# Sharing each layer norm between ScalarE and VectorE in a four-sublayer transformer kernel, with a new order of all steps

## The chip, the cores and the metric

One core of a Trainium2 chip runs the whole program in one launch. Its engines work side by side, each through a list of its own: TensorE (PE; PEld is its weight load), VectorE (DVE), ScalarE (ACT), GpSimd (POOL), and SyncE (SP), which here only starts transfers. The metric is the device time of the launch in microseconds. All times without a unit are microseconds.

## The reference

The input x has 4 batches of 256 tokens with 128 channels. Four sublayers follow each other, each as `x = x + f(layernorm(x))`:

```python
x = x + xcond0(_layernorm(x), ctx, ctx, tau, delta)   # 16 heads of 8, 64 context tokens
x = x + ffn0(_layernorm(x))                           # gate of 16 experts, best 2, and a shared one
x = x + xcond1(_layernorm(x), ctx, ctx, tau, delta)
x = x + ffn1(_layernorm(x))                           # 8 experts, each takes its 65 best tokens
def _layernorm(x, eps=1e-05):
    m = mean(x, -1); v = var(x, -1)
    return (x - m) / sqrt(v + eps)
```

ffn0 computes all 16 experts for each token and weighs them. In ffn1 each expert picks the 65 tokens of a batch that score highest for it, runs two matrices of 128x512 and 512x128 with a gelu between them, and the results are added back at the tokens' places. There are 16 layer norms of 256x128 in all: sublayers s = 0 to 3, batches b = 0 to 3.

## The kernel before, in words

A batch lies as two tiles of 128 tokens (q = 0, 1; QT = 2), tokens on partitions. Every piece of work is a small function with the sublayer or layer, the batch and often a PSUM bank as arguments, such as `(exp, 0, 2, 1, 3)`: layer 0, batch 2, quarter 1, bank 3. Each engine has a list of such steps written out by hand, which it goes through strictly in order: GpSimd from line 481, ScalarE from 654, VectorE from 942, TensorE from 1281. Between engines there are semaphores alone. An engine whose next step waits holds everything behind it. There are eight PSUM banks; `claim` (982) makes TensorE wait, before it writes a bank, until the bank's last reader is done, and so the bank numbers in the lists set waits too.

A layer norm goes through five steps on four engines:
- `stats(s, b)` (742, VectorE): mean and variance of both tiles.
- `root(s, b)` (432, GpSimd): four small instructions, lines 437 to 440, to 1/sqrt(v + eps) and the shift, for both tiles at once.
- `normalise(s, b)` (528, ScalarE): two activations, one for each tile, each raises `xn_ready[b]` by one.
- `turn_x(s, b)` (1011, TensorE): transposes both tiles.
- `xnT_copy(s, b)` (539, ScalarE): copies them out of PSUM.

The readers of xn besides turn_x are `residual_base` (442, odd sublayers: x plus xn), `part_cast` (606) and the next `root`, which may not overwrite before the old values were used.

An attention of layer l and batch b: `project_q` and `q_copy`; `scores` (1046, four banks); `score_max` (767, VectorE, two reductions of 1.2 each at line 774, and in layer 0 four small operations that split the maximum in three parts, 782 to 785; in layer 1 GpSimd does that in `split_max`, 457); `turn_max`, `nmT_copy`; `scores_T` and `less_max` (again four banks); four `exp` (557, ScalarE); `values`, `att_u_copy`, `turn_values`; `normalise_att` (787, VectorE); `turn_att`, `attT_copy`, `project_out`, `residual`.

ffn0: `gate`, `gate_logits`, `gate_tanh`, `route` (817, nine small VectorE instructions) and `turn_weights` give the weights, which SP stores and spreads by DMA. `up0(n)` with n = 0 to 35 (nine a batch; 0, 9, 18, 27 are the first of each), `tanh0(n)`, `gate_up0(n)` (839, VectorE), `weigh0` (473, GpSimd, one for each of eight pairs of experts), and nine `down0(b, i)`, then `residual(1, b)`.

ffn1 goes by halves f of two batches: `router`, `router_softmax`, `router_exp`, `router_scores`, `turn_scores`, then `choose_first`, seven `choose_round` and `choose_end` (873 to 904), a serial chain on VectorE that finds the 65 best tokens. `turn_slots`, `slotT_copy`, `make_onehot` and `gather` collect them; the slots also go by SP to DRAM and back as spread rows, for `gate_slots` (922). Then eight `up1`, `gelu`, `down1`, five `turn_y` and `scatter` and `finish`. `keep_warm(n, bank)` (989) is n matmuls on zeros.

Of the kernel before, what the change touches and what calls it, by code (L numbers as in the profile page):

```python
# [79 lines left out]
def build(nc, x, ctxT, wT, cols, rows, slots, wg, wu, wd, wds, w1, w2, out):  # L80
# [8 lines left out]
    with ExitStack() as ctx:  # L89
# [6 lines left out]
        def sems(name, n=B):  # L96
            return [sem(f"{name}{i}") for i in range(n)]
# [291 lines left out]
        def _(pool):  # L389
# [52 lines left out]
            def residual_base(s, b):  # L442
# [10 lines left out]
                else:  # L453
                    pool.wait_ge(xn_ready[b], QT * (s + 1))
# [944 lines left out]
```

## Time and profile before

| What | Value |
|---|---|
| Time, median of 2 runs (lowest, highest) | 183.85 (181.84, 185.87) |
| Profiled execution: time / its span | 181.6 / 179.8 |
| Granted TensorE clock, mean | 0.989 |
| DMA | 15.54 MB, 86 GB/s |
| Largest group of TensorE by time | line 1171 (up0), 21.8 and 19.0 |
| Largest of VectorE | line 774 (maxima), 16 reductions, 18.8 |
| ScalarE's normalisation, line 531 | 32 activations, 14.0 |

The span is the time from the first to the last instruction; the time is measured around it. In the rows, `PE ps L1171 x4` is four records of line 1171 (a float32 matmul leaves two records). `x2 | 14.0, 484 | 5.2 <-POOL` in a group reads: how often, busy time and mean duration in ns, idle time of the engine just before, and what ended it. In a timeline a row has start, duration, engine, line, operation, output and inputs, count, and in brackets the idle time before it with its releaser.

### The profile page before, as it was taken

Reading aid. Unit: us, or ns where it says so; the run is one execution under the profiler, and the core shown is the slowest. Engines: PE = TensorE matmul, PEld = TensorE weight load, DVE = VectorE, ACT = ScalarE, POOL = GpSimd, SP = SyncE. Lnnn points to the kernel's source line nnn. Section 1 sums busy time; section 2 is a strip of 40 time slices with the busy share of each in tenths; the row PEclk is TensorE's granted clock in tenths of the full one; section 3 lists DMA queues with packets and bytes.
Section 4 is the critical chain, followed back from the end, with each engine's and each line's share of the span. In section 5 each row is a group of like instructions: output and inputs, shape, how many; then the busy total and the mean of one; then the engine's idle time right before and its main releaser. Section 6 shows DMA issues by size and latency. Waiting matters only on the chain.

```text
span 179.8 us, 4175 instructions
## 1 busy us (share of the span) xinstructions
PE 166.7 (93%) x1436; PEld 132.0 (73%) x1436; DVE 123.6 (69%) x364; ACT 101.9 (57%) x271; POOL 67.4 (37%) x154
## 2 busy tenths in 40 slices
PE   7996699999999999999999998598989999999994
PEld 2564465576889887877778984364889898899993
DVE  4679868449998958839858339999927898633031
ACT  3496365596470442493372754534789883287810
POOL 6898000233298873755554883200230140000000
PEclk9999999999999999999999999969999999999999
DMA  5999500000434362330000000240310044230001
GB/s 168 324 439 430 251 0 5 0 5 5 128 109 135 108 158 79 107 130 0 4 0 2 4 0 0 93 152 4 86 39 0 4 136 106 70 112 0 0 4 58
DMA packets 12615, 15.54 MB, mean 86 GB/s; under 512 B 1713, under 2 KB 11825, under 8 KB 12338
## 3 DMA queue, kind: packets, MB, share of 16 engines
q1 hardware_dynamic: 12160, 14.88, 24.6%
q10 hardware_dynamic: 434, 0.38, 0.7%
q8 instruction: 12, 0.20, 0.5%
q14 instruction: 9, 0.07, 0.1%
HBM read 14.62 MB, written 0.64 MB: 85 GB/s over the span
## 4 chain that ended last, share of the span: by engine, by line
PE 62%; DVE 23%; issue 7%; DMA 3%; SPq 2%; ACT 1%; DVEq 0%; ACTq 0%
PE ps L1171 13%; PE ps L1186 7%; PE ps L1240 5%; PE ps L1059 4%; PE ps L1251 4%; PE ps L1273 4%; DVE rows L886 3%; DVE smax L774 3%; PE ps L1086 3%; DVE m L885 3%; PE ps L995 3%; SPq L380 2%; PE ps L1110 2%; PE ps L1025 2%; PE ps L1122 2%
## 5 line engine op out<-in xcount | busy, mean ns | idle before, releaser
L598 ACT ACTIVATE sg<-ps 128x256 f32<-128x256 f32 (+1 forms) x36 | 13.7, 382 | 16.1 <-PE ps L1171 14.6
L774 DVE TENSOR_REDUCE smax<-ps 128x16 f32<-128x1024 f32 x16 | 18.8, 1219 | 5.1 <-PE ps L1062 4.8
L563 ACT ACTIVATE probs_wide<-ps 128x512 f32<-128x512 f32 x32 | 17.0, 606 | 9.1 <-PE ps L1097 9.1
L1171 PE MATMUL ps<-xnT,wg_sb 128*128 128x256 f32 x72 | 21.8, 391 | 0.0
L649 ACT ACTIVATE wg_sb<-ps,cols_sb 128x130 f32<-128x130 f32 x64 | 18.1, 377 | 2.8 <-PE ps L1240 2.0
L1171 PE MATMUL ps<-xnT,wu_sb 128*128 128x256 f32 x64 | 19.0, 379 | 0.0
L1186 PE MATMUL ps<-wd_sb,hid 128*128 128x128 f32 x144 | 18.9, 278 | 0.0
L846 DVE SCALAR_TENSOR_TENSOR sg<-sg,ps 128x256 f32<-128x256 f32 x32 | 13.3, 415 | 7.4 <-ACT sg L598 7.0
L437 POOL TENSOR_SCALAR veps<-mv 128x2 f32<-128x2 f32 x16 | 3.6, 224 | 39.3 <-DVE mv L751 38.5
L1186 PEld LDWEIGHTS ps<-wd_sb,hid 128*128 128x128 f32 x144 | 17.5, 192 | 0.8 <-POOL hid L479 0.3
L1251 PE MATMUL ps<-wg_sb,w_sb 128*128 128x130 f32 x128 | 17.0, 278 | 0.6 <-ACT wg_sb L649 0.6
L531 ACT ACTIVATE xn<-xs,shift,rstd 128x128 f32<-128x128 f32 x32 | 14.0, 484 | 5.2 <-POOL shift L440 5.1
L1240 PE MATMUL ps<-xsel,w_sb 128*128 128x130 f32 x128 | 16.5, 278 | 0.3 <-ACT wg_sb L649 0.3
L1251 PEld LDWEIGHTS ps<-wg_sb,w_sb 128*128 128x128 f32 x128 | 15.4, 191 | 1.3 <-ACT wg_sb L649 0.9
L1240 PEld LDWEIGHTS ps<-xsel,w_sb 128*128 128x128 f32 x128 | 15.1, 191 | 1.0 <-ACT wg_sb L649 0.4
L847 DVE SCALAR_TENSOR_TENSOR hid<-sg,ps 128x256 f32<-128x256 f32 x32 | 13.5, 421 | 1.1
L479 POOL TENSOR_TENSOR hid<-hid,gated_wide 128x256 f32<-128x256 f32 x16 | 11.5, 727 | 6.6 <-DVE hid L847 6.5
L1171 PEld LDWEIGHTS ps<-xnT,wg_sb 128*128 128x128 f32 x72 | 11.9, 190 | 2.3 <-issue 0.8
L1171 PEld LDWEIGHTS ps<-xnT,wu_sb 128*128 128x128 f32 x64 | 12.2, 190 | 1.6
L479 POOL TENSOR_TENSOR hid<-hid,wb 128x256 f32<-128x256 f32 x16 | 11.3, 727 | 3.6 <-DVE hid L847 3.4
L439 POOL TENSOR_TENSOR rstd<-veps,mhalf 128x2 f32<-128x2 f32 x16 | 11.5, 719 | 0.0
L1086 PE MATMUL ps<-q,k_blk 32*128 32x256 f32 x128 | 10.1, 433 | 1.2 <-ACT q L547 0.7
(149 smaller groups left out, 322.7 us busy)
## 6 DMA issues: line engine op xcount, KB each, us to landing
w_sb<-in_w SPq DMA_DIRECT2D x2, 2048.0 KB, 13.5
wb<-wgt_rows SPq DMA_DIRECT2D x16, 128.0 KB, 2.9
gated_wide<-wgt_rows SPq DMA_DIRECT2D x16, 128.0 KB, 3.0
wg_sb<-in_wg SPq DMA_DIRECT2D x1, 576.0 KB, 5.9
gated_wide<-score_rows SPq DMA_DIRECT2D x4, 130.0 KB
hid<-slot_rows SPq DMA_DIRECT2D x8, 65.0 KB
probs_wide<-score_rows SPq DMA_DIRECT2D x4, 130.0 KB
xs<-in_x SPq DMA_DIRECT2D x4, 128.0 KB, 4.3
```

The costliest lines, as they stand in the source:

```text
L479: pool.tensor_tensor(h, h, wb[b % 2][:, c, :], ALU.mult).then_inc(hid0_ready, 1)
L531: act.activation(xn[b][:, q, :], xs[b][:, q, :], ACT.Identity, bias=shift[b][:, q:q + 1], scale=rstd[b][:, q:q + 1]).then_inc(xn_ready[b], 1)
L563: act.activation(probs[n % 2][:, 2 * r:2 * r + 2, :], ps[:, bank, :].rearrange("p (j s) -> p j s", j=2), ACT.Exp, scale=ISQ).then_inc(prob ...
L598: act.activation(sg[n % NG0][rows_in], ps[rows_in, bank, 0:S], ACT.Tanh, scale=0.5).then_inc(th0_ready, 1)
L649: ins = act.activation(hid1[e % 2][:, j, :], src, ACT.Gelu, bias=cols_sb[:, C_B1 + NJ * e + j:C_B1 + NJ * e + j + 1])
L774: dve.tensor_reduce(smax[n % 2][:, 0, qt], src, AX.X, ALU.max, negate=True).then_inc(max_read, 1)
L847: dve.scalar_tensor_tensor(hid0[b // BH][:, c, b % BH], g[:], 0.5, ps[:, bank, S:2 * S], ALU.mult, ALU.mult).then_inc(gu_ready, 1)
L1086: pe.matmul(ps[:, bank + r, i * S:(i + 1) * S], k_blk[l][rows_of(r), b, 2 * i:2 * i + 2].rearrange("p e k -> p (e k)"), q32[b][rows_of(r)] ...
L1171: ins = pe.matmul(ps[:, bank, k * S:(k + 1) * S], w[:, e, :].rearrange("d e i -> d (e i)"), xnT[b][:], start=True, stop=True)
L1186: ins = pe.matmul(ps[:, bank, q * D:(q + 1) * D], hid0[b // BH][:, c, b % BH, q * P:(q + 1) * P], wd_sb[:, c, :], start=(i == 0 and q == 0 ...
L1240: ins = pe.matmul(ps[:, banks[j // 2], (j % 2) * BH * CAP:(j % 2 + 1) * BH * CAP], w1_sb[:, e, j * P:(j + 1) * P], xsel[:, e].rearrange("p ...
L1251: ins = pe.matmul(ps[:, bank, 0:BH * CAP], w2_sb[:, e, j, :], hid1[e % 2][:, j, :], start=(j == 0), stop=(j == NJ - 1))
```

## The change

Each normalisation is divided. ScalarE keeps the first tile of each batch. The second is done by a new VectorE step, `normalise2(s, b)`, one tensor_scalar with two per-partition operands (times rstd, plus shift), which raises a semaphore of its own, `xn2_ready[b]`. Every reader of both tiles waits for both semaphores. Besides, the order of the steps is another in all four lists, many PSUM banks are others, and the keep_warm matmuls are 31 instead of 28. No other step is added or removed; SP's list is the same. The functions:

```diff
@@ semaphores
         xn_ready = sems("xn_ready")
+        xn2_ready = sems("xn2_ready")
@@ GpSimd, root(s, b)
                 if s:
-                    pool.wait_ge(xn_ready[b], QT * s)
+                    pool.wait_ge(xn_ready[b], s)
+                    pool.wait_ge(xn2_ready[b], s)
@@ GpSimd, residual_base(s, b)
-                    pool.wait_ge(xn_ready[b], QT * (s + 1))
+                    pool.wait_ge(xn_ready[b], s + 1)
+                    pool.wait_ge(xn2_ready[b], s + 1)
@@ ScalarE, normalise(s, b)
                 act.wait_ge(rstd_ready[b], s + 1)
-                for q in range(QT):
-                    act.activation(xn[b][:, q, :], xs[b][:, q, :], ACT.Identity, bias=shift[b][:, q:q + 1],
-                                   scale=rstd[b][:, q:q + 1]).then_inc(xn_ready[b], 1)
+                act.activation(xn[b][:, 0, :], xs[b][:, 0, :], ACT.Identity, bias=shift[b][:, 0:1],
+                               scale=rstd[b][:, 0:1]).then_inc(xn_ready[b], 1)
@@ ScalarE, part_cast(b, i)
-                    act.wait_ge(xn_ready[b], QT * 4)
+                    act.wait_ge(xn_ready[b], 4)
+                    act.wait_ge(xn2_ready[b], 4)
@@ VectorE
+            def normalise2(s, b):
+                dve.wait_ge(rstd_ready[b], s + 1)
+                dve.tensor_scalar(xn[b][:, 1, :], xs[b][:, 1, :], rstd[b][:, 1:2], shift[b][:, 1:2], ALU.mult,
+                                  ALU.add).then_inc(xn2_ready[b], 1)
@@ TensorE, turn_x(s, b)
-                    pe.wait_ge(xn_ready[b], QT * s + q + 1)
+                    pe.wait_ge(xn2_ready[b] if q else xn_ready[b], s + 1)
```

The parts of the new lists that matter most. VectorE, start, the middle of ffn0, and the router of half 0:

```diff
-                (clear,), (stats, 0, 0), (stats, 0, 1), (stats, 0, 2), (delta_parts,), (k_direct, 0, 6),
-                (stats, 0, 3), (score_max, 0, 0, 0), (v_prep, 0, 7), (score_max, 0, 1, 0), (v_prep, 1, 4),
-                (score_max, 0, 2, 4), (score_max, 0, 3, 4), (normalise_att, 0, 0, 7), (normalise_att, 0, 1, 6),
-                (residual, 0, 0, 7), (stats, 1, 0), (normalise_att, 0, 2, 7), (residual, 0, 1, 6), (stats, 1, 1),
+                (clear,), (stats, 0, 0), (stats, 0, 1), (normalise2, 0, 0), (stats, 0, 2), (delta_parts,),
+                (normalise2, 0, 1), (k_direct, 0, 5), (normalise2, 0, 2), (score_max, 0, 0, 0), (stats, 0, 3),
+                (score_max, 0, 1, 0), (normalise2, 0, 3), (v_prep, 0, 7), (v_prep, 1, 4), (score_max, 0, 2, 0),
+                (normalise_att, 0, 0, 5), (score_max, 0, 3, 0), (normalise_att, 0, 1, 5), (residual, 0, 0, 4),
+                (stats, 1, 0), (normalise2, 1, 0), (normalise_att, 0, 2, 7), (residual, 0, 1, 5), (stats, 1, 1),
...
+                (normalise_att, 0, 3, 4), (gate_logits, 1, 5), (stats, 1, 2), (gate_up0, 6, 7), (residual, 0, 3, 4),
+                (stats, 1, 3), (normalise2, 1, 2), (gate_up0, 7, 3), (gate_up0, 8, 2), (normalise2, 1, 3),
...
-                (stats, 3, 1), (residual, 1, 2, 7), (stats, 2, 2), (residual, 1, 3, 5), (stats, 2, 3),
-                (router_softmax, 0, 6), (router_scores, 0), (score_max, 1, 2, 0), (choose_first, 0, 7),
-                (choose_round, 0, 1), (score_max, 1, 3, 0), (choose_round, 0, 2), (choose_round, 0, 3),
+                (gate_up0, 34, 3), (gate_up0, 35, 5), (score_max, 1, 2, 0), (residual, 1, 3, 7), (stats, 2, 3),
+                (router_softmax, 0, 5), (router_scores, 0), (normalise2, 2, 3), (choose_first, 0, 7),
+                (choose_round, 0, 1), (choose_round, 0, 2), (choose_round, 0, 3), (score_max, 1, 3, 4),
+                (choose_round, 0, 4), (choose_round, 0, 5), (normalise_att, 1, 2, 3), (choose_round, 0, 6),
+                (choose_round, 0, 7), (choose_end, 0), (slotT_copy, 0, 6), (make_onehot, 0, 0, 0),
```

TensorE, the attention of layer 0, the stretch ahead of the router, and the steps between turn_scores(1) and turn_slots(1):

```diff
-                (project_q, 0, 2, 6), (turn_x, 0, 3, 7), (turn_max, 0, 0, 5), (project_q, 0, 3, 7),
-                (scores_T, 0, 0, 0), (less_max, 0, 0, 0), (scores, 0, 2, 4), (turn_max, 0, 1, 1), (keep_warm, 3, 2),
-                (scores_T, 0, 1, 0), (less_max, 0, 1, 0), (scores, 0, 3, 4), (turn_max, 0, 2, 1), (values, 0, 0, 2),
+                (turn_max, 0, 0, 5), (scores_T, 0, 0, 0), (less_max, 0, 0, 0), (turn_max, 0, 1, 6),
+                (turn_x, 0, 3, 0), (keep_warm, 2, 7), (scores_T, 0, 1, 4), (less_max, 0, 1, 4), (scores, 0, 2, 0),
+                (values, 0, 0, 5), (values, 0, 1, 7), (project_q, 0, 3, 6), (turn_values, 0, 0, 5),
+                (turn_max, 0, 2, 7), (scores, 0, 3, 0), (scores_T, 0, 2, 4), (less_max, 0, 2, 4),
...
-                (down0, 3, 7, 5), (turn_x, 2, 2, 7), (down0, 3, 8, 5), (project_q, 1, 2, 7), (router, 0, 6),
-                (scores, 1, 2, 0), (keep_warm, 1, 7), (turn_scores, 0, 7), (turn_x, 2, 3, 6), (keep_warm, 1, 5),
+                (up0, 35, 5), (scores, 1, 2, 0), (down0, 3, 2, 7), (down0, 3, 3, 7), (turn_x, 3, 0, 6),
+                (down0, 3, 4, 7), (down0, 3, 5, 7), (down0, 3, 6, 7), (down0, 3, 7, 7), (down0, 3, 8, 7),
+                (turn_max, 1, 2, 6), (router, 0, 5), (scores_T, 1, 2, 0), (less_max, 1, 2, 0), (turn_scores, 0, 7),
+                (turn_x, 2, 3, 6), (keep_warm, 3, 5), (project_q, 1, 3, 6), (keep_warm, 2, 7), (scores, 1, 3, 4),
...
+                (turn_scores, 1, 5), (turn_y, 0, 1, 4), (up1, 0, 4, 7, 3), (scatter, 0, 1, 6, 2), (up1, 0, 5, 5, 4),
+                (up1, 0, 6, 1, 0), (down1, 0, 4, 7), (down1, 0, 5, 5), (up1, 0, 7, 7, 4), (turn_y, 0, 2, 3),
+                (down1, 0, 6, 5), (down1, 0, 7, 7), (turn_y, 0, 3, 5), (scatter, 0, 2, 6, 2), (turn_y, 0, 4, 7),
+                (turn_slots, 1, 4), (scatter, 0, 3, 6, 2), (scatter, 0, 4, 6, 2), (gather, 1, 0, 0, 7),
```

ScalarE, attention of layer 0, and GpSimd, around the last weigh0 steps:

```diff
+                (normalise, 0, 3), (exp, 0, 0, 0, 0), (nmT_copy, 0, 1, 6), (xnT_copy, 0, 3, 0), (exp, 0, 0, 1, 1),
+                (exp, 0, 0, 2, 2), (exp, 0, 0, 3, 3), (exp, 0, 1, 0, 4), (exp, 0, 1, 1, 5), (exp, 0, 1, 2, 6),
...
+                (split_max, 1, 1), (weigh0, 2, 7), (root, 3, 0), (part_less, 0, 0), (part_less, 0, 1),
+                (residual_base, 2, 2), (root, 2, 2), (root, 3, 1), (weigh0, 3, 0), (weigh0, 3, 1), (weigh0, 3, 2),
+                (weigh0, 3, 3), (weigh0, 3, 4), (weigh0, 3, 5), (part_less, 1, 0), (weigh0, 3, 6), (part_less, 1, 1),
+                (weigh0, 3, 7), (split_max, 1, 2), (residual_base, 2, 3), (root, 2, 3), (split_max, 1, 3),
```

## Rows read from the trace of the kernel before

**Rows 1.** The page's part 1, busy time, share of the span and instructions of each engine.

```profile
PE 166.7 (93%) x1436; PEld 132.0 (73%) x1436; DVE 123.6 (69%) x364; ACT 101.9 (57%) x271; POOL 67.4 (37%) x154
```

**Rows 2.** The page's part 4, shares by engine of the chain that ended last.

```profile
PE 62%; DVE 23%; issue 7%; DMA 3%; SPq 2%; ACT 1%; DVEq 0%; ACTq 0%
```

**Rows 3.** Windows: stretch, length, busy PE, PEld, DVE, ACT, POOL with counts, clock, DMA.

```profile
12.20:38.30 26.10, 21.90 (x270) 13.54 (x269) 18.90 (x39) 16.04 (x38) 6.91 (x16) 1.00 0.33 140
38.30:105.90 67.60, 66.83 (x507) 55.33 (x507) 50.12 (x172) 35.71 (x95) 40.91 (x82) 1.00 0.21 65
105.90:124.20 18.30, 15.43 (x164) 9.09 (x163) 16.50 (x46) 8.46 (x19) 4.47 (x14) 0.91 0.19 60
124.20:177.20 53.00, 51.35 (x438) 48.06 (x438) 30.60 (x80) 34.93 (x108) 5.22 (x12) 1.00 0.17 47
...
40.00:56.00 16.00, 15.90 (x108) 13.06 (x108) 14.53 (x59) 9.46 (x29) 9.38 (x20) 1.00 0.24 76
```

**Rows 4.** Groups of lines 531 and 900: count, busy, duration in ns.

```profile
L531 ACT ACTIVATE xn<-xs,shift,rstd 128x128 f32<-128x128 f32 x32 | 14.0, 484 | 5.2 <-POOL shift L440 5.1
...
L900 DVE TENSOR_SCALAR rows<-rows x2: 282/282/282, 121.8 to 149.3; 16x256 f32<-16x256 f32 x2
```

**Rows 5.** Timeline, GpSimd's root of (1,0) and ScalarE's pair behind it.

```profile
34.91 0.22 POOL L437 TENSOR_SCALAR veps<-mv 128x2 f32<-128x2 f32 x1 [17.58 <-DVE mv L751]
...
36.17 0.20 POOL L440 TENSOR_TENSOR shift<-shift,rstd 128x2 f32<-128x2 f32 x1
...
36.45 0.86 ACT L531 ACTIVATE xn<-xs,shift,rstd 128x128 f32<-128x128 f32 x2
```

**Rows 6.** Timeline, VectorE's line 783 twice and GpSimd's additions of line 452.

```profile
14.31 2.77 POOL L452 TENSOR_TENSOR xb<-xs,rows_sb 128x256 f32<-128x256 f32 x4
...
15.11 0.66 DVE L783 TENSOR_TENSOR smax<-smax,nm 128x32 f32<-128x32 f32 x1
...
30.06 0.19 DVE L783 TENSOR_TENSOR smax<-smax,nm 128x32 f32<-128x32 f32 x1
```

**Rows 7.** Timeline of stretch A, from the exponentials of batch 0 to up0(0).

```profile
22.03 2.06 ACT L563 ACTIVATE probs_wide<-ps 128x512 f32<-128x512 f32 x4 [1.52 <-PE ps L1097]
...
22.23 0.71 PE L1059 MATMUL ps<-k_blk,q 32*128 32x256 f32 x8 [0.19 <-issue]
...
30.57 0.36 DVE L796 RECIPROCAL rsum<-ps 128x32 f32<-128x32 f32 x1
...
32.66 0.36 DVE L796 RECIPROCAL rsum<-ps 128x32 f32<-128x32 f32 x1 [1.28 <-PE ps L1122]
...
33.59 0.42 DVE L806 TENSOR_TENSOR xs<-ps,xb 128x256 f32<-128x256 f32 x1
...
37.36 0.36 DVE L796 RECIPROCAL rsum<-ps 128x32 f32<-128x32 f32 x1 [2.54 <-PE ps L1122]
...
38.26 0.89 PE L1171 MATMUL ps<-xnT,wg_sb 128*128 128x256 f32 x3
```

**Rows 8.** Timeline of stretch C, TensorE's scores(1,2) and VectorE.

```profile
106.84 0.71 PE L1059 MATMUL ps<-k_blk,q 32*128 32x256 f32 x8
...
107.89 0.32 PE L1062 MATMUL ps<-dl_rows,ones_rows 32*128 32x256 bf16 x4
...
108.24 2.36 DVE L774 TENSOR_REDUCE smax<-ps 128x16 f32<-128x1024 f32 x2
...
112.71 2.36 DVE L774 TENSOR_REDUCE smax<-ps 128x16 f32<-128x1024 f32 x2 [0.31 <-DVE rows L886]
...
122.84 1.29 DVE L903 TENSOR_TENSOR slot<-rows 16x256 bf16<-16x256 f32 x1
```

**Rows 9.** Timeline of stretch D, VectorE's gate_slots(0,0) and TensorE's turn_slots(1).

```profile
133.77 0.75 DVE L927 SCALAR_TENSOR_TENSOR gated_wide<-hid,cols_sb,gated_wide 104x512 f32<-104x512 bf16 x1 [3.26 <-DMA hid<-slot_rows]
...
151.91 0.20 PE L1214 MATMUL ps<-ident_b,slot 16*128 16x16 bf16 x2 [0.40 <-DVE y_wide L934]
```

**Rows 10.** Chain of waits in stretch D: start, us, what; eight records are one step.

```profile
161.52 1.83 PE ps L1251 x16
```

More of the change, by code:

```diff
@@ new lines, in _ @@
+                (stats, 1, 3), (normalise2, 1, 2), (gate_up0, 7, 3), (gate_up0, 8, 2), (normalise2, 1, 3),
+                (route, 1, 5), (gate_up0, 9, 7), (gate_up0, 10, 4), (gate_up0, 11, 0), (gate_up0, 12, 3),
+                (gate_up0, 13, 2), (gate_up0, 14, 7), (residual, 1, 0, 6), (stats, 2, 0), (gate_logits, 2, 5),
+                (route, 2, 5), (normalise2, 2, 0), (gate_up0, 15, 6), (gate_up0, 16, 4), (gate_up0, 17, 3),
+                (score_max, 1, 0, 0), (gate_up0, 18, 6), (gate_up0, 19, 5), (residual, 1, 1, 7), (stats, 2, 1),
@@ new lines, in _ @@
+                (gate_up0, 20, 6), (gate_up0, 21, 7), (normalise2, 2, 1), (gate_up0, 22, 6), (gate_up0, 23, 5),
+                (gate_up0, 24, 4), (gate_up0, 25, 7), (score_max, 1, 1, 0), (normalise_att, 1, 0, 6),
+                (gate_up0, 26, 7), (gate_up0, 27, 5), (gate_up0, 28, 4), (gate_up0, 29, 7), (residual, 2, 0, 6),
+                (stats, 3, 0), (gate_logits, 3, 7), (route, 3, 7), (normalise2, 3, 0), (normalise_att, 1, 1, 6),
+                (residual, 1, 2, 5), (stats, 2, 2), (residual, 2, 1, 6), (stats, 3, 1), (gate_up0, 30, 5),
@@ new lines, in _ @@
+                (up0, 12, 3), (up0, 13, 2), (turn_weights, 1, 5), (down0, 0, 1, 6), (down0, 0, 2, 6), (up0, 14, 7),
+                (turn_x, 1, 3, 5), (down0, 0, 3, 6), (down0, 0, 4, 6), (down0, 0, 5, 6), (down0, 0, 6, 6),
+                (down0, 0, 7, 6), (down0, 0, 8, 6), (down0, 1, 0, 7), (gate, 2, 5), (up0, 15, 6), (up0, 16, 4),
+                (up0, 17, 3), (turn_weights, 2, 5), (turn_x, 2, 0, 2), (down0, 1, 1, 7), (project_q, 1, 0, 6),
+                (down0, 1, 2, 7), (down0, 1, 3, 7), (down0, 1, 4, 7), (scores, 1, 0, 0), (down0, 1, 5, 7),
@@ new lines, in _ @@
+                (down0, 1, 6, 7), (up0, 18, 6), (up0, 19, 5), (down0, 1, 7, 7), (down0, 1, 8, 7), (up0, 20, 6),
+                (turn_max, 1, 0, 5), (up0, 21, 7), (scores_T, 1, 0, 0), (less_max, 1, 0, 0), (up0, 22, 6),
+                (turn_x, 2, 1, 7), (up0, 23, 5), (project_q, 1, 1, 7), (up0, 24, 4), (up0, 25, 7), (scores, 1, 1, 0),
+                (values, 1, 0, 6), (up0, 26, 7), (turn_values, 1, 0, 6), (up0, 27, 5), (up0, 28, 4),
+                (turn_max, 1, 1, 6), (turn_att, 1, 0, 3), (up0, 29, 7), (scores_T, 1, 1, 0), (less_max, 1, 1, 0),
@@ new lines, in _ @@
+                (keep_warm, 2, 6), (scores_T, 1, 3, 4), (less_max, 1, 3, 4), (turn_att, 1, 2, 3), (keep_warm, 6, 2),
+                (values, 1, 3, 7), (turn_slots, 0, 6), (turn_values, 1, 3, 7), (project_out, 1, 2, 6),
+                (gather, 0, 0, 0, 5), (gather, 0, 0, 1, 4), (turn_att, 1, 3, 7), (up1, 0, 0, 5, 4),
+                (up1, 0, 1, 7, 6), (project_out, 1, 3, 3), (up1, 0, 2, 2, 1), (gather, 0, 1, 0, 3), (down1, 0, 0, 5),
+                (gather, 0, 1, 1, 7), (turn_x, 3, 2, 6), (up1, 0, 3, 4, 0), (turn_x, 3, 3, 2), (down1, 0, 1, 6),
@@ L1333, in _ @@
+                (turn_y, 1, 4, 7), (scatter, 1, 2, 5, 2), (scatter, 1, 3, 5, 2), (scatter, 1, 4, 5, 2),
             ):
```

203 lines of the change are left out of this document (81 added, 122 removed).

## The prediction

> **What bounds the kernel now.** I read four views, coarse to fine. The busy shares [rows 1] show TensorE at 93%, but the list holds 28 matmuls on zeros (line 995), which compute nothing, so "93%" is not 93% useful. The chain of waits [rows 2] agrees: TensorE has 62% of it, VectorE 23%, ScalarE 1%. The engine that the split relieves is the one that hardly stands on the chain.
>
> The windows [rows 3] cut the run where its character changes:
> - A, 12.2 to 38.3: attention of layer 0. TensorE 21.9 of 26.1 busy, part of it zeros; the row maxima of VectorE pace it.
> - B, 38.3 to 105.9: experts of layer 0 and half of layer 1's attention. TensorE 66.8 of 67.6: bound by its work. VectorE has 50.1, but 14.5 of 16.0 in 40 to 56: nearly full there.
> - C, 105.9 to 124.2: router of half 0 and its eight selection rounds, serial on VectorE (16.5 of 18.3). TensorE waits or multiplies zeros.
> - D, 124.2 to 177.2: the last experts. TensorE 51.4 of 53.0.
> A saving counts in A and C by the VectorE chain, in B and D only by TensorE work.
>
> **The change, part by part.** I follow both lists step by step, with durations of this trace. The sum is made against this execution: 181.6 for a span of 179.8, 1.8 around it. Its runs were 181.84 and 185.87, median 183.85, so my base lies at the fast end, 2.25 under the median.
>
> *The split.* One ScalarE activation of 0.48 goes per normalisation, 16 in all, 7.7 of ScalarE time [rows 4]. VectorE gets 16 tensor_scalars of 128x128. The nearest rows are the tensor_scalar of 256 elements a partition, 0.28, above [rows 4], and an uncontended 32-element operation, 0.19, below [rows 6]. I take 0.25, for the per-partition operands: 4.0 on VectorE. A copy of the wait also stands in VectorE's queue, for root on GpSimd: 34.91 to 36.37, 1.46 [rows 5]. In the new order one to four other VectorE steps stand between a stats and its normalise2; (1,0) has none and stands some 1.6, but behind it is only normalise_att(0,2), which in this trace waited 2.5 until 37.36 [rows 7]. ScalarE's pair took 0.86 [rows 5], the halves side by side take the longer, 0.48: the tile is ready 0.4 earlier where nothing else holds it. Where TensorE has other work meanwhile, as it nearly always has in B, this brings nothing.
>
> *Contention.* Beside four GpSimd additions in a row (14.31, 2.77 long), VectorE's small subtraction took 0.66; alone, the same line took 0.19 [rows 6]. So a normalise2 that starts beside such an addition (2.77/4 = 0.7 each) may cost 0.25 + 0.7 = 0.95, and root's end is just when GpSimd starts its next one. At 0.95 each the split costs VectorE 15.2 instead of 4.0. I take the low value, because most normalise2 stand behind other VectorE work and GpSimd has long gaps, and keep the high one as a rival. The Trainium skill (SBUF — State Buffer, Who interferes with whom) says the second SBUF port pair of VectorE is GpSimd's too, locked for a whole instruction, and that tensor_scalar can take it. By that rule the high value is the one to expect wherever the two meet; the trace agrees in its 0.66 row, but no row shows it for a tensor_scalar.
>
> *A.* For it: project_k(1) leaves the path to the first maxima; v_prep of both layers no longer splits the first two maxima; normalise_att(0,0) goes ahead of score_max(0,3), so less is left behind the last maximum: before, both normalise_att and 1.28 of waiting stood there, 30.57 to 33.5 [rows 7]. Against it: the scores of batch 2 used banks 4 to 7 and ran at 22.23, beside the four exponentials of batch 0 (22.03 to 24.09) [rows 7]. Now they write banks 0 to 3, stand behind scores_T(0,1), and must wait for all four of these exponentials, with nmT_copy and xnT_copy mixed in. I place scores(0,2) at 24.3 instead of 22.2, score_max(0,3) ending at 33.5 instead of 30.6, then one normalise_att (0.8), residual(0,0) at 34.4 instead of 33.59. From there to up0(0) the steps are the same. A: +0.5. Bounds: if the exponentials come as early as the order seems to want, residual(0,0) is at 32.2 and up0(0) at 36.3, -2.0; if every normalise2 ahead of the maxima meets an addition, 3 x 0.7 more, +2.6.
>
> *B.* The same 36 up0, 36 down0, gates and attention steps stand before router(0). Added ahead of it: scores(1,2), 106.84 to 108.2 [rows 8], and turn_max: +1.4 of TensorE work. turn_max(1,2) also waits for score_max(1,2) (2.36) behind gate_up0(35) and for split_max behind the last weigh0 on GpSimd, which now has root(3,0), root(3,1), root(2,2) and two part_less before or among weigh0(3,...). I work out that weigh0(3,7) and down0(3,8) end together and take 0.3 of standing; bounds 0 and 1.5. The normalise2 of layer-0 experts: 3 in the nearly full stretch 40 to 56, 3 x 0.25 = 0.75 against 1.5 idle [rows 3], hidden; without that cover they cost 3 x 0.95 - 1.5 = 1.4. gate(3) and route(3) move from 56 to far later, which frees as much. B: +1.7.
>
> *C.* Router to selection: score_max(1,2), 2.36, stood between router_scores and choose_first [rows 8]; it is gone from there. normalise_att(1,2), 0.8, comes in between rounds; normalise2(2,3) stands where choose_first waits for turn_scores anyway (its cover: router_exp, router_scores and turn_scores take about what root takes). score_max(1,3), at 112.71, stays inside the rounds, which end with line 903 at 124.1. C: -2.36 + 0.8 = -1.6; bounds -2.1 (ScalarE's shorter half feeds scores(1,3) sooner) and -0.6 (normalise2 stands a full 1.0).
>
> *D.* The same TensorE steps. After slot(0), VectorE stood 3.26 until the slot rows had landed at 133.77 [rows 9]; both normalise2(3,...) and their wait fall into this gap. On TensorE, before turn_scores(1), there are nine steps of the 0.9 class (up1, down1, scatter; two are 1.83 [rows 10]) where there were eight, and ten instead of eleven between it and turn_slots(1), which already waited 0.40 [rows 9]. The selection chain between the two is unchanged, so up to 0.9 of work no longer covers it. D: +0.4, bounds 0 and 0.9. SP's broadcasts for both halves keep their order and count.
>
> Sum: +0.5 + 1.7 - 1.6 + 0.4 = +1.0, 181.6 + 1.0 = 182.6. Own range of this case: 180.4 to 184.8.
>
> **Rivals.**
> - *A comes out early* (faster side). ScalarE, with half of each normalisation gone, serves exponentials and copies sooner, scores(0,2) isn't late, up0(0) at 36.3. -2.0 + 1.4 - 2.1 + 0 = -2.7: 178.9. For it: TensorE has 4.2 idle in A besides zeros [rows 3]. Against: the bank's last reader is ScalarE's fourth exponential, which the split doesn't shorten.
> - *The port pair* (slower side). Every normalise2 meets a GpSimd operation. It decides if its mean is above about 0.6. From 182.6: three ahead of the maxima of A, 3 x 0.7 = 2.1; 40 to 56, 1.4; the one before choose_first 0.7: 186.8, 3% above the base. For it: the 0.66 row [rows 6]. Against: GpSimd is busy in only 6.9 of the 26.1 of A and 40.9 of the 67.6 of B [rows 3].
> - *The split does nothing* and only the order acts: turn_x needs both halves, and VectorE's half comes last in its queue. Then the exposed ones, (1,0), (2,3) and (3,3), come some 0.3 later: 183.5.
>
> **Chances and range.** Forecast 0.45, early A 0.25, port pair 0.17, no effect 0.13. The likeliest case gives 182.6. Two per cent, 3.6, is about what a measurement of this kernel can tell from no change. Under 178.0 is the far half of the early case and a little of the forecast's error: 0.17. Over 185.2 is most of the port case with a little more: 0.17. Within: 0.66. The range, 178.6 to 186.0, leaves out the ends of these two cases, 0.2 together.
>
> **What would show it.** A: residual(0,0) at 34.4 and up0(0) at 38.8; scores(0,2) released by an exponential. If it starts near 22, my step is wrong. B: router(0) near 108, preceded by a short wait of turn_max. C: router(0) to slot(0) in 16.7 instead of 18.3, no maxima between router_scores and choose_first. D: turn_slots(1) waiting a microsecond, the distance from it to the end unchanged. Split: normalise2 near 0.25; if its mean is 0.6 or more, the port rival is at work. VectorE busy 127.6, ScalarE 94.2. The prediction falls if B has gaps on TensorE over 2 in sum, since its work is otherwise fixed.

## The result

The changed kernel is slower. The profiled execution took 187.45 with a span of 185.7; before it was 181.6 and 179.8. Over all runs the median is 189.11 (11 runs, 184.95 to 189.37) against 181.86 (10 runs of the kernel before, 180.45 to 186.41); the ratio of the undisturbed runs is 1.024, 95% interval 1.019 to 1.030. In some launches of these kernels TensorE has its full clock only from about 13 instead of about 5 on, and scores(0,0) starts at 13.4 to 14.0 instead of 10.1 to 11.0; the ratios and the spans called undisturbed leave these launches out, and I measure below from scores(0,0), where the delay is over. The forecast was 182.6, range 178.6 to 186.0.

The page of the changed kernel, busy shares, TensorE's granted clock in 40 slices, and the shares of the chain:

```profile
PE 168.8 (91%) x1439; PEld 132.6 (71%) x1439; DVE 129.5 (70%) x380; ACT 95.7 (52%) x255; POOL 67.9 (37%) x154
...
PEclk9999558999999999999999999999999999999999
...
PE 56%; DVE 26%; issue 7%; ACT 5%; DMA 2%; POOL 2%; ACTq 1%; POOLq 0%
```

Against [rows 1] VectorE gained 5.9 and ScalarE lost 6.2, as the split should do. Against [rows 2] the chain moved from TensorE (62 to 56) to VectorE and ScalarE. The new thing is the clock row: two slices at half, 18.6 to 27.9.

The four stretches, bounded by the same steps as [rows 3], then the hole in A and the stretch at the low clock:

```profile
12.20:41.80 29.60, 23.88 (x265) 14.99 (x263) 18.94 (x46) 14.91 (x34) 7.45 (x17) 0.83 0.30 129
41.80:112.30 70.50, 68.79 (x532) 55.89 (x533) 55.77 (x181) 32.62 (x87) 42.26 (x86) 1.00 0.21 62
112.30:130.00 17.70, 14.31 (x148) 7.89 (x147) 15.50 (x46) 7.94 (x18) 2.97 (x9) 1.00 0.20 63
130.00:183.00 53.00, 51.02 (x436) 47.83 (x436) 31.41 (x81) 33.31 (x104) 5.97 (x12) 1.00 0.16 47
17.00:19.00 2.00, 0.00 (x0) 0.00 (x0) 2.00 (x2) 0.57 (x2) 1.43 (x5) 0.89 1.00 426
18.57:28.81 10.24, 9.09 (x82) 5.60 (x86) 3.07 (x11) 5.10 (x11) 0.03 (x1) 0.50 0.23 98
```

Every step's start read from the timelines gives this account. A ends at up0(0), B at router(0), C at turn_slots(0), D at the last scatter:

| | before | after | difference | predicted |
|---|---|---|---|---|
| A (start of up0(0)) | 38.26 | 41.80 | +3.5 | +0.5 |
| B | 67.65 | 70.52 | +2.9 | +1.7 |
| C | 18.28 | 17.69 | -0.6 | -1.6 |
| D | 51.93 | 51.96 | 0.0 | +0.4 |
| span | 179.8 | 185.7 | +5.9 | +1.0 |

**A.** TensorE in the timeline of the changed kernel:

```profile
16.23 0.27 PE L1086 MATMUL ps<-ident_b,nm 128*128 128x128 bf16 x2
19.41 2.09 PE L1098 MATMUL ps<-q,k_blk 32*128 32x256 f32 x16 [2.91 <-DVE smax L783]
...
24.04 2.09 PE L1098 MATMUL ps<-q,k_blk 32*128 32x256 f32 x16
...
26.33 1.08 PE L1071 MATMUL ps<-k_blk,q 32*128 32x256 f32 x8
```

Line 1086 is turn_max(0,0), line 1098 scores_T, line 1071 at 26.33 is scores(0,2). TensorE stands 2.91 and, 0.84 before it resumes, its clock falls to 1.2 GHz, from 18.57 to 28.81 (the window at 0.50 above). The eight products of scores_T(0,0), sixteen records, then take 2.09 where the full clock takes 1.15 (below), and scores(0,2) takes two pieces of 1.08. Before the change no such hole was there: turn_x(0,3) stood right ahead of turn_max(0,0) and project_q(0,3) behind it, and the waiting lay in three pieces of 0.96, 0.80 and 0.68 with work between them. In the new order both steps come elsewhere. The matmuls on zeros moved too: seven of 28 stood between scores(0,0) and up0(0), now two of 31.

**C.** VectorE after the change, beside [rows 8]; the line by itself is the first selection round of the kernel before:

```profile
114.92 0.34 DVE L760 TENSOR_SCALAR xn<-xs,rstd,shift 128x128 f32<-128x128 f32 x1 [0.20 <-POOL shift L443]
115.29 0.42 DVE L887 MAX8 m<-ps 16x8 f32<-16x256 f32 x1
...
119.66 2.35 DVE L783 TENSOR_REDUCE smax<-ps 128x16 f32<-128x1024 f32 x2 [0.56 <-DVE rows L895]
...
123.84 0.36 DVE L805 RECIPROCAL rsum<-ps 128x32 f32<-128x32 f32 x1
```

```profile
110.52 0.41 DVE L878 MAX8 m<-ps 16x8 f32<-16x256 f32 x1
```

From router(0) to the first selection round it is now 2.97 and was 4.61: -1.64, not -2.36, since the router scores' way over TensorE, which lay beside the maxima before, now stands bare, with normalise2(2,3) in it. The rounds took 14.72 instead of 13.67: one normalise_att (0.73), and the last maxima waited 0.56 instead of 0.31.

**The split itself.** The 16 normalise2, from the view of tile xn on VectorE:

```profile
L760 DVE TENSOR_SCALAR xn<-xs,rstd,shift x16: 314/344/729, 7.2 to 138.7; 128x128 f32<-128x128 f32 x16
```

Median 0.34, mean 0.41; the longest, 0.73, starts at 78.80 beside a GpSimd multiplication that began at 78.72.

### The profile page after: what moved, and what is told of

It reads as the page before. It is cut to its first block, busy times and chain, and to the rows that moved or that the text cites. A ratio compares the mean times of both kernels' runs of the same rounds, so it can differ in the third digit from the quotient of the medians.

```text
span 185.7 us, 4184 instructions
## 1 busy us (share of the span) xinstructions
PE 168.8 (91%) x1439; PEld 132.6 (71%) x1439; DVE 129.5 (70%) x380; ACT 95.7 (52%) x255; POOL 67.9 (37%) x154
## 4 chain that ended last, share of the span: by engine, by line
PE 56%; DVE 26%; issue 7%; ACT 5%; DMA 2%; POOL 2%; ACTq 1%; POOLq 0%
PE ps L1183 10%; PE ps L1198 7%; PE ps L1252 6%; DVE smax L783 6%; PE ps L1263 5%; PE ps L1071 4%; PE ps L1285 4%; PE ps L1238 3%; DVE rows L895 3%; PE ps L1098 3%; DMA wT_sb<-in_wT 2%; DVE m L894 2%; ACT probs_wide L566 2%; PE ps L1030 2%; PE ps L1037 2%
## 5 line engine op out<-in xcount | busy, mean ns | idle before, releaser
L1098 PE MATMUL ps<-q,k_blk 32*128 32x256 f32 x128 | 11.0, 464 | 3.1 <-DVE smax L783 2.9
L1071 PE MATMUL ps<-k_blk,q 32*128 32x256 f32 x128 | 10.9, 429 | 1.0 <-DVE smax L783 0.6
L1007 PE MATMUL ps<-zeros_b 128*128 128x512 bf16 x31 | 10.4, 469 | 1.0 <-DVE zeros_b L720 1.0
```

The lines of the kernel that those rows point to most:

```text
L1071: pe.matmul(dst[r], q32[b][rows_of(r), at], k_blk[l][rows_of(r), b].rearrange("p e k -> p (e k)"), start=True, stop=False)
L1098: pe.matmul(ps[:, bank + r, i * S:(i + 1) * S], k_blk[l][rows_of(r), b, 2 * i:2 * i + 2].rearrange("p e k -> p (e k)"), q32[b][rows_of(r)] ...
```

## The experiments

"From the first scores" means the distance from scores(0,0) to the last scatter. It is 165.36 before and 171.49 after in the profiled executions. From here on A is counted from scores(0,0) too. This table has each profiled execution, and where in it the clock fell to 1.2 GHz (start and length, from its launch):

| Kernel | A | B | C | D | From the first scores | Clock at 1.2 GHz |
|---|---|---|---|---|---|---|
| before | 27.50 | 67.65 | 18.28 | 51.93 | 165.36 | 117.89, 3.41 (in C) |
| changed | 31.31 | 70.52 | 17.69 | 51.96 | 171.49 | 18.57, 10.24 |
| changed, 11 zeros | 27.99 | 70.57 | 17.69 | 51.96 | 168.20 | none |
| changed, 4 zeros | 27.43 | 70.57 | 17.72 | 51.95 | 167.67 | none |
| changed, again | 29.97 | 70.57 | 17.70 | 51.95 | 170.19 | 19.15, 6.83 |
| changed, 11 zeros, again | 27.83 | 70.57 | 17.69 | 51.96 | 168.05 | none |
| order only | 29.88 | 70.67 | 18.07 | 52.34 | 170.96 | 23.02, 6.83 |
| split only | 28.70 | 68.41 | 18.52 | 51.21 | 166.84 | 20.92, 3.41 |
| order only, 11 zeros | 28.20 | 70.66 | 18.08 | 54.12 | 171.07 | 128.21, 3.41 (in D) |
| 11 zeros, normalise2 twice | 29.90 | 73.26 | 17.71 | 53.43 | 174.30 | 15.74 and 131.79, 3.41 each |
| 11 zeros, scores(1,2) back | 27.77 | 68.98 | 20.07 | 51.97 | 168.78 | none |
| before, additions later | 25.99 | 67.68 | 18.28 | 51.59 | 163.55 | 116.40, 3.41 (in C) |
| the same, again | 25.98 | 67.93 | 18.46 | 51.49 | 163.86 | 118.57, 3.41 (in C) |
| before, additions later, split of (3,2), (3,3) | 25.98 | 67.81 | 18.27 | 52.16 | 164.22 | none |
| changed, mended in A, 11 zeros | 27.75 | 70.55 | 17.71 | 51.96 | 167.97 | none |
| changed, mended in A, 6 zeros | 26.82 | 70.57 | 17.69 | 51.95 | 167.04 | none |

**Fill the hole.** Eleven, or four, products on zeros between turn_max(0,0) and scores_T(0,0):

```diff
-                (turn_max, 0, 0, 5), (scores_T, 0, 0, 0), (less_max, 0, 0, 0), (turn_max, 0, 1, 6),
+                (turn_max, 0, 0, 5), (keep_warm, 11, 6), (scores_T, 0, 0, 0), (less_max, 0, 0, 0), (turn_max, 0, 1, 6),
```

> The changed kernel with eleven matmuls on zeros put between turn_max(0,0) and scores_T(0,0), where TensorE stood idle from 16.5 to 19.4 of the span; nothing else. Theory 'clock': the granted clock fell to half at 18.6 for 10.2 us because TensorE had been idle, and scores_T(0,0), scores_T(0,1) and scores(0,2) took 2.09, 2.09 and 2.36 instead of 1.15, 1.15 and 1.37. Filled, the clock stays at full speed there, those three take their short times, up0(0) starts near 38.8 instead of 41.8, and the time falls by about 3 us (ratio to the kernel before near 1.01 instead of 1.024). Rival 'order': stretch A is late by banks and exponentials, not by the clock: the time stays, up0(0) stays at 41 to 42.

> The same with four matmuls on zeros instead of eleven: they start when q(0,2) has been copied, near 16.8, and end near 17.7, so that some 1.7 us of idle time stay before scores_T(0,0). Theory 'clock': the idle time is shorter than the 2.9 us after which the clock fell, and of the size of gaps in the kernel before at which it did not fall (0.96 and less) or a little above; either the clock stays and the time is that of the eleven, or it falls again later and the time is that of the changed kernel; the granted clock of the stretch decides which. Rival 'order': no difference from the changed kernel in either.

TensorE with eleven:

```profile
16.96 2.55 PE L1007 MATMUL ps<-zeros_b 128*128 128x512 bf16 x11 [0.24 <-ACT q L550]
19.62 1.15 PE L1098 MATMUL ps<-q,k_blk 32*128 32x256 f32 x16
...
24.00 0.71 PE L1071 MATMUL ps<-k_blk,q 32*128 32x256 f32 x8 [0.22 <-ACT probs_wide L566]
```

scores_T(0,0) starts 0.2 later than without the zeros and takes 1.15; the clock stays full in the whole body of the run; up0(0) is at 38.56 instead of 41.80. A is 27.99 against 27.50 before: with the clock out of it, near the +0.5 of the prediction, and this contains what the zeros themselves cost. B, C and D are as in the changed kernel (70.57, 17.69, 51.96). With four zeros there is an idle of 1.15 before scores_T(0,0) and no fall, and A is 27.43, so that A without the clock lies between -0.1 and +0.5. But the ratios were 1.025 (1.021 to 1.029) and 1.025 (1.011 to 1.038), no better than the change's 1.024, on another chip; so I put both on one.

**The same two on one chip, to size the clock.**

> The changed kernel once more, on one chip with the same kernel with eleven zeros. Its undisturbed spans so far were 183.1 at a granted clock of 0.991, 184.2 twice at 0.981, 185.3 and 185.7 at 0.972. Theory (the clock falls behind the hole before scores_T(0,0), for a stretch that differs by execution): again spans between 183 and 186 that grow by about 1.2 for each 0.01 of clock lost, and a clock below 1.0 in every one. Rival (the profiled execution was an exception): spans near 183 with clocks over 0.99.

> The changed kernel with eleven zero matmuls ahead of scores_T(0,0), once more. Theory (the clock is what the zeros save): spans of 182.0 to 182.6 at a clock of 1.0, that is 1 to 3 less than the changed kernel on the same chip, and 2.5 to 3 more than the kernel before. Rival (the zeros cost what they save): the same time as the changed kernel to within 0.5.

The changed kernel: spans of 181.8 at a granted clock of 1.0, 183.2 at 0.991, 184.1 and 184.4 at 0.981, 185.4 at 0.972; ratio 1.018 (1.010 to 1.027). With eleven zeros: 182.1, 182.2 and 182.4 at 1.0, 183.0 at 0.991; ratio 1.013 (1.008 to 1.017). Before: 179.3 to 180.1. The two intervals overlap, so the ratios alone do not settle it; the two profiles do: A is 29.97 against 27.83, and B, C and D agree to 0.01. The clock row of this profile of the changed kernel:

```profile
PEclk9999569999999999999999999999999999999999
```

This fall lasts from 19.15 to 25.98; scores_T(0,0) and scores_T(0,1) take 2.09, but scores(0,2) is at full clock again, and up0(0) is at 40.51. Four of the five have a mean clock under 1.0 and one has not, and the more clock is lost the longer the span: 1.4, 2.3 and 2.6 above the 181.8 of the full clock in three, 3.6 in the longest. So the theory holds with two corrections: the profiled execution was at the bad end, and one had no fall at all.

**Only the order, only the split.** In the first, normalise and its counts are as before and the 16 normalise2 are gone, in the new order (ScalarE's function is shown); in the second, normalise2 stands in the old order:

```diff
-                act.activation(xn[b][:, 0, :], xs[b][:, 0, :], ACT.Identity, bias=shift[b][:, 0:1],
-                               scale=rstd[b][:, 0:1]).then_inc(xn_ready[b], 1)
+                for q in range(QT):
+                    act.activation(xn[b][:, q, :], xs[b][:, q, :], ACT.Identity, bias=shift[b][:, q:q + 1],
+                                   scale=rstd[b][:, q:q + 1]).then_inc(xn_ready[b], 1)
```

> The new order alone: ScalarE normalises both tiles at the places of normalise, and the sixteen normalise2 steps are taken out of VectorE's list. Theory: the order makes the loss. The hole of TensorE before scores_T(0,0) comes from the new order (turn_x(0,3) and project_q(0,3) no longer stand in it), so the clock falls here too and the time is within 1.5 us of the changed kernel, 185 to 188, up0(0) at 41 or later. Rival 'split': the VectorE steps (6.6 us busy, up to 0.73 each beside GpSimd) make the loss: without them the time is back near 182.

> The split alone in the old order: sixteen normalise2 steps put into VectorE's old list where root has just ended, ScalarE does one tile. Theory: the split by itself costs little: VectorE gets about 6 us more, mostly in gaps, ratio to the kernel before 1.00 to 1.01, no low clock before 100 us. Rival 'split': ratio 1.02 or more, normalise2 above 0.5 on average, TensorE waits for VectorE in 40 to 60.

Order only: 170.96 from the first scores (171.49 with both), with B 70.67 and a hole at the same place:

```profile
21.88 1.15 PE L1093 MATMUL ps<-q,k_blk 32*128 32x256 f32 x16 [2.48 <-DVE smax L781]
...
25.40 2.09 PE L1093 MATMUL ps<-q,k_blk 32*128 32x256 f32 x16
```

Its one undisturbed run has a span of 184.1. Split only: 166.84, ratio 1.018 (1.010 to 1.026) from two undisturbed runs. A is 28.70 against 27.50, and here too the clock falls, 20.92 to 24.33, after idles of 1.27, 0.80 and 0.68. B +0.8, C +0.2, D -0.7. My expectation, a ratio of 1.00 to 1.01 and no low clock before 100, missed in both. So either half by itself is slower, and nearly all of B's loss is the order's.

**The order, with the zeros.** The same as order only, with the eleven zeros.

> The new order without the split (ScalarE normalises both tiles, no normalise2) and with the eleven matmuls on zeros between turn_max(0,0) and scores_T(0,0), so that it differs from the changed kernel with those zeros in the split alone. Counted from scores(0,0) to the last scatter, so that the start of the launch is out: with the split and the zeros it was 168.2. Theory 'the split is nearly neutral': 167.5 to 169. Rival 'the split costs, by VectorE time and GpSimd's additions': 166.5 or less, stretch B (up0(0) to router(0)) a microsecond or more shorter than 70.6. Rival 'the split helps': 169.5 or more.

A 28.20 and B 70.66, against 27.99 (27.83 in the second profile) and 70.57 with the split: in the new order the split neither costs nor saves there beyond 0.4. C is 18.08 against 17.69, so there the split saves 0.4. In all it is 171.07 against 168.20, but 2.2 of this is D (54.12), where the clock fell from 128.21 to 131.63. Spans of 183.9 and 185.4 stand against 182.1 to 183.0, so the split may help the new order by 1 to 2; which part of that is D's clock I can't tell. Two more executions of it had spans of 186.4 and 186.5.

**VectorE's normalise2 twice.** The changed kernel with eleven zeros; the second result goes into a tile that nobody reads:

```diff
+                mark(dve.tensor_scalar(xn_extra[:, b], xs[b][:, 1, :], rstd[b][:, 1:2], shift[b][:, 1:2], ALU.mult, ALU.add))
```

> The changed kernel with the eleven zeros, and each normalise2 preceded by a copy of itself into a tile that nobody reads: VectorE gets 16 more tensor_scalars, some 6.6 us at their measured mean of 0.41. Theory 'VectorE's added time is mostly hidden': from scores(0,0) to the last scatter 168.2 grows by 0.5 to 2.5, what lies ahead of row maxima and choose_first. Rival 'VectorE is at its bound': it grows by 4 or more, and then the split's own VectorE time would explain the loss of stretch B.

+6.1 from the first scores, for 16 instructions. B +2.7 (73.26), A +1.9 (with a fall of the clock from 15.74 to 19.15 in it), C 0, D +1.5 (a fall again, 131.79 to 135.20). My theory, +0.5 to +2.5, missed; the rival's 4 or more came, though the clock has a part in it. In B the clock is full, and 2.7 is the clean figure: VectorE's time there is not free. In the new order a first set of normalise2 costs nothing in B (70.57 against 70.66 without) and a second one 2.7. Whether the ScalarE halves pay for the first set, or room on VectorE that a second set exceeds, or whether the copy costs by making each tile ready later, is not shown.

**scores(1,2) back behind router(0).** The changed kernel with eleven zeros, with scores(1,2), its maxima and what hangs on them on four engines where the kernel before had them, and two zeros fewer in C (a line of TensorE's list is shown):

```diff
-                (up0, 35, 5), (scores, 1, 2, 0), (down0, 3, 2, 7), (down0, 3, 3, 7), (turn_x, 3, 0, 6),
+                (up0, 35, 5), (down0, 3, 2, 7), (down0, 3, 3, 7), (turn_x, 3, 0, 6),
```

> The changed kernel with the eleven zeros, but scores(1,2), turn_max(1,2) and score_max(1,2) again behind router(0) and router_scores(0), as in the kernel before, with split_max and the exponentials of (1,2) moved along. Theory (my sum): stretch B falls from 70.6 by 1.4 of TensorE work and 0.3 of waiting to 68.9; the stretch from router(0) to turn_slots(0) rises from 17.7 by 2.36 of maxima less 0.6 of a turn_scores that they cover, to 19.4; in all no change within 0.5. Rival 'the advance of scores(1,2) is what costs': the sum of both stretches falls by 1 or more. Rival 'B's extra is waiting spread over its order': B stays above 69.5.

B 68.98 and C 20.07: 89.05 together, against 88.26 with scores(1,2) ahead and 85.93 before. The advance is worth 0.8, as B's +1.6 and C's -2.4 say; I had expected no change within 0.5. What B still has over the kernel before, 1.3, is in the rest of the order.

**Before, with the additions behind the maxima.** The port question by itself, on the kernel before:

```diff
+                        pool.wait_ge(max_ready[0], 1)
                         pool.wait_ge(x_ready[b], s)
```

> The kernel before with one wait more: GpSimd's four residual_base(0,*) (additions of 0.72) start only when the first row maximum has been split, instead of beside VectorE's four small operations of score_max(0,0), which took 0.52 to 0.76 each where the same four take 0.18 to 0.19 alone. Theory 'port pair': those four take 0.19 each again, score_max(0,0) takes 3.1 instead of 4.97, and what hangs on VectorE's chain comes earlier: up0(0) by 1 to 1.8, the time by 0.5 to 1.5 below the kernel before. Rival 'something else slowed them' (waits for nm_zero or semaphores): no change in their durations.

> The kernel before with one wait more on GpSimd: residual_base(0,*) may not start before the first maxima are done (the same program as the one that ran as 'before with the additions behind the first maxima'). That run had a span of 177.7 against 179.8 and up0(0) 1.8 earlier. My theory (the port pair: VectorE's small operations beside GpSimd's four additions took 0.52 to 0.76 instead of 0.19) expects the same here: four small operations at 0.19, up0(0) near 36.5, a ratio to the kernel before of 0.985 to 0.995. Rival: the earlier run was only a lucky one, ratio 1.00 with an interval on both sides.

VectorE's four small operations behind the first maxima, and GpSimd's additions, in the first of the two:

```profile
14.27 0.19 DVE L783 CAST nm<-smax 128x32 bf16<-128x32 f32 x1
14.49 0.19 DVE L784 TENSOR_TENSOR smax<-smax,nm 128x32 f32<-128x32 f32 x1
14.60 0.18 DVE L785 TENSOR_TENSOR nm<-smax,nm 128x32 bf16<-128x32 f32 x1
14.82 0.19 DVE L786 TENSOR_TENSOR nm<-smax,nm 128x32 bf16<-128x32 f32 x1
...
15.18 2.78 POOL L453 TENSOR_TENSOR xb<-xs,rows_sb 128x256 f32<-128x256 f32 x4 [0.76 <-DVE nm L786]
```

They are 0.18 to 0.19, where beside the additions they took 0.52 to 0.76: [rows 6] show one, the other three are these, in the kernel before:

```profile
14.56 0.52 DVE L782 CAST nm<-smax 128x32 bf16<-128x32 f32 x1
...
15.70 0.76 DVE L784 TENSOR_TENSOR nm<-smax,nm 128x32 bf16<-128x32 f32 x1
16.49 0.65 DVE L785 TENSOR_TENSOR nm<-smax,nm 128x32 bf16<-128x32 f32 x1
```

From the first scores it is 163.55 and 163.86, against 165.36; A is 1.5 shorter in both. The mechanism is clear, the gain in the times is less so: 180.65, 180.79 and 180.99 against 180.86 and 182.54 on the first chip, and a ratio of 0.997 (0.992 to 1.001) over more runs on the second. Five of its twelve runs there had a clock of 1.0 and spans of 178.1 to 178.5; before had 0.99 in nearly all undisturbed ones and 177.3 to 179.7, most of them 178.9 to 179.7.

**With the split where VectorE is idle.** Add normalise2 for (3,2) and (3,3) alone, in the old order.

> The kernel before with that wait, and the split of the normalisation only for batches 2 and 3 of the last layer, where VectorE stands idle after slot(0); all else, the order too, is the kernel before. Theory (the split by itself is harmless or slightly useful where VectorE is idle; the split alone run had the stretch from turn_slots(0) to the last scatter shorter by 0.7): 0.3 to 0.7 less than the kernel that has the wait alone, stretch A unchanged against it. Rival (TensorE has other work there, the tile being ready 0.4 earlier brings nothing): no difference to within 0.3 in the same stretch.

164.22 from the first scores, not less than 163.55 or 163.86; ratio 0.995 (0.990 to 1.001). No gain can be told, so my theory falls; D is 52.16 against 51.59 and 51.49, so the rival's "no difference to within 0.3" did not come either.

**The changed kernel, mended in A.** Eleven zeros, and GpSimd's multiplications of k_block(1) behind the first two maxima; then six zeros:

```diff
+                pool.wait_ge(max_ready[0], 2)
...
-                (k_block, 1), (root, 0, 3), (fill_ones,), (root, 1, 0), (residual_base, 1, 0), (root, 1, 1),
+                (root, 0, 3), (k_block, 1), (fill_ones,), (root, 1, 0), (residual_base, 1, 0), (root, 1, 1),
```

> The changed kernel with eleven zero matmuls ahead of scores_T(0,0) (as in the run with eleven), and on GpSimd root(0,3) ahead of k_block(1), which waits for two maxima: its multiplications no longer run beside score_max(0,0). In the run with eleven, score_max(0,0) took 4.24 from its first reduction to its last small operation; free of GpSimd it would take 3.1. Theory (port pair): 3.1, scores_T(0,0) and up0(0) 1.1 earlier than with eleven, up0(0) 37.5, span about 181.5. It stays above the kernel before, because the 1.4 of TensorE work and the 1.5 of small gaps in the layer-0 experts are still there: ratio 1.01 to 1.015. Rival (the maxima aren't what sets A after the hole is filled; the fourth batch's tiles are): up0(0) within 0.3 of 38.6.

> The kernel of the run before this one (changed kernel, eleven zero matmuls, GpSimd's multiplications behind the first two maxima) with six zero matmuls instead of eleven. There, score_max(0,0) came 1.14 earlier, but scores_T(0,0) only 0.19, for the eleven (2.55) began at 19.94 behind the q copy and ended where scores_T(0,0) began. Theory (the filler has become the bound): six take 1.4, scores_T(0,0) comes 7.8 to 8.0 after scores(0,0) instead of 8.86, up0(0) about 26.8 after it instead of 27.75, ratio near 1.008. Rival (the exponentials and tiles behind it set the time): up0(0) 27.5 or more after scores(0,0). Third: the shorter filler lets the clock fall after all; then scores_T(0,0) takes 2.09 and up0(0) comes over 28.5 after scores(0,0).

With eleven zeros the maxima were 1.1 faster, but up0(0) only 0.2 (27.75 from scores(0,0); ratio 1.013, 1.008 to 1.018). That is the rival's number, but not by the tiles of the fourth batch: the filler had become what TensorE waited out, as six show:

```profile
16.60 1.47 PE L1008 MATMUL ps<-zeros_b 128*128 128x512 bf16 x6 [0.46 <-ACT q L551]
18.16 1.15 PE L1099 MATMUL ps<-q,k_blk 32*128 32x256 f32 x16
```

scores_T(0,0) is 7.94 behind scores(0,0) instead of 8.86, up0(0) 26.82, and the clock stays full: as expected to 0.1. A is now 0.7 shorter than before the change; the ratio is 1.008 (1.006 to 1.010), what B leaves.

## Why the prediction was wrong

- **A, +3.5 instead of +0.5.** The work and the waits were sized near enough: with eleven zeros and a full clock A is 0.3 to 0.5 longer than before, scores(0,2) starts at 24.00 where I had put 24.3, released by the exponential, and residual(0,0) at 34.14 where I had 34.4. The step that failed is the sum of A, which had no term for what TensorE's idle time does to its clock: 31.31 against 27.99, 3.3, in the profiled execution. I weighed each wait by its own length. I had [rows 3] with TensorE 4.2 idle in A and a clock of 1.00, and saw in it only room; the same rows have 0.91 in C, where the clock of the kernel before had fallen, and I did not ask why. Behind it stand these lines of the kernel before, an idle of 1.64 and then scores_T(1,3) at 2.09:

```profile
117.89:121.30 3.41, 3.41 (x32) 2.40 (x29) 3.12 (x11) 1.30 (x3) 0.00 (x0) 0.50 0.46 143
...
116.36 0.27 PE L1074 MATMUL ps<-ident_b,nm 128*128 128x128 bf16 x2 [1.64 <-ACT probs_wide L563]
...
118.00 2.09 PE L1086 MATMUL ps<-q,k_blk 32*128 32x256 f32 x16
```

  In C it cost nothing that shows (C is 18.28, and 18.27 in the experiment with the split of (3,2) and (3,3), which had no fall there), for VectorE's chain sets C; in A TensorE's steps were on the path. Moving turn_x(0,3) and project_q(0,3) away joined short waits into one of 2.9, though the new order shows that nothing stands between turn_max(0,0) and scores_T(0,0) any more. The Trainium skill (TensorE: Matmul & The Clock Gate, Why this matters for your kernels) warns against idle gaps between bursts of matmuls, because the clock goes back; the 2.91 row and the clock row behind it agree.
- **B, +2.9 instead of +1.7.** The work was right: scores(1,2) and turn_max were put at 1.4, and with them back behind router(0) B falls by 1.6. The step that failed is the term for waits, taken at 0.3, with 1.5 as its bound: what B has beyond the 1.4 is about 1.5. No single wait carries it. The named waits of TensorE from up0(0) to router(0), in the kernel with eleven zeros (engine, line waiting, what ended it: sum, times, longest):

```profile
PE ps L1030 <- DVE hid L856: 0.4, 1, 0.4
PE ps L1122 <- ACT probs_wide L566: 0.3, 1, 0.3
PE ps L1168 <- DVE wgt L845: 0.2, 1, 0.2
PE ps L1143 <- DVE att_sb L806: 0.2, 1, 0.2
PE ps L1134 <- ACT att_u L574: 0.2, 1, 0.2
PE ps L1086 <- POOL nm L469: 0.2, 1, 0.2
```

  The last is the wait of turn_max(1,2) for split_max that I had put at 0.3, so the one wait that I followed was nearly right, and the rest I had put at nothing without following it. That the order and not the split makes them is shown (order only 70.67, split only 68.41). A fuller VectorE does not explain them: it was busy for 55.8 of B after the change and 50.1 before, but only 52.8 in the order-only kernel, whose B is as long. Which steps of the order make them is open.
- **C, -0.6 instead of -1.6.** The maxima did leave (-2.36) and normalise_att did come (+0.7). I had named normalise2(2,3)'s cover, the way of the router scores, but did not charge for the way itself, which the maxima had hidden until then: +0.7. The wait before the last maxima, +0.25, was not in the sum either. The upper bound, -0.6, is what came, but for these reasons: it was made with a normalise2 of 1.0, and that one took 0.34.
- **D, 0.0 instead of +0.4.** Within its bounds; turn_slots(1) did wait longer, 0.87 instead of 0.40, and it was given back elsewhere.
- **The split.** normalise2 took 0.41 in the mean, not 0.25, above both rows that I had bounded it by (0.19 and 0.28); even where GpSimd stood still it took 0.34. On VectorE 6.6 instead of 4.0.
- **The rivals.** The port pair decides at a mean above 0.6 and is not the cause: 0.41, and the three ahead of the first maxima took 0.31 to 0.36. It gave a time (186.8) near the profiled one, for another reason: a time that fits does not show a mechanism. But the same contention sits elsewhere, in the small operations behind the first maxima, in both kernels. "The split does nothing" is nearly true in A and B of the new order (28.20 against 27.99, 70.66 against 70.57), but not in C (18.08 against 17.69), and what it was to explain, 0.9 over the forecast, is B's waits and C. "A comes out early" did not happen: the fourth exponential of batch 0 releases the bank, as I had argued against it.
- **The range.** Its chances were worked out for 178.0 and 185.2, and the range was then given as 178.6 to 186.0 without a sum of its own.

In an execution without the fall the changed kernel took 183.58, 1.0 over the forecast. The clock adds up to 3.6, and this carried the profiled time out of the range; of the five executions of the second measurement three lay inside it. The errors of A, B and C, 3.0, 1.2 and 1.0, lay on one side, and only D's, 0.4, on the other.

## What to carry to other kernels

Before steps are taken away from TensorE's list, add up the idle time that then stands in one piece, and read the clock row of every profile for what such a piece costs: here a hole of 2.7 to 2.9 cost 1.4 to 3.6 in most executions and nothing in one, and in the mended kernel six matmuls on zeros (1.47 in a place where TensorE waited anyway) kept the clock full. One profile is not enough for this: compare the mean clock of several executions. A filler is sized to the hole; too long, it becomes the wait. What has hidden behind a step that moves away must be charged when it goes.

## What the runs showed of the hardware

- TensorE's clock fell to 1.2 GHz around or behind idle pieces of 2.91, 2.72 and 2.48; but also behind 1.64 (kernel before, in C), 1.42 (normalise2 twice, in A), 1.27 with 0.80 and 0.68 soon after (split only), and 1.11 and 1.12 ahead of turn_slots(0) (normalise2 twice; order only with zeros). It did not fall behind 1.95 (split only, in C), 1.64 (before, with the split of the last two), 1.15 (four zeros), or the same 1.11 ahead of turn_slots(0) in other kernels. So the length of the idle piece does not decide alone here, and what else does is not shown. In five executions of the same program on one chip the mean clock was 1.0, 0.991, 0.981, 0.981 and 0.972. The fall began at 18.57 in one, before the next matmul, and at 19.15 in another, about when it started. In the order-only kernel scores_T(0,0), right behind the idle, still ran at full clock, and scores_T(0,1) did not.
- VectorE's small operations of 128x32 took 0.49 to 0.76 in most cases beside GpSimd's additions and multiplications (one cast beside them took 0.18) and 0.18 to 0.19 without them. The Trainium skill (SBUF — State Buffer, Who interferes with whom) states that a VectorE instruction with two SBUF inputs contends with a GpSimd instruction that reads SBUF; the rows with two inputs, line 783 to 785 of the kernel before, agree.
- The 128x128 tensor_scalar in float32 with two per-partition operands took 0.31 to 0.36 in twelve of sixteen cases, one of them beside GpSimd's additions, and 0.50 to 0.73 in four, all beside GpSimd's additions or multiplications.
